# Three-layer decoder on one core: attention's transposes of q and k moved behind the slot's projection, retention's output sums moved to GpSimd

## The edit

In attention, TensorE's transpose of normalised q or k (`turn`) is issued after the projection that shares its slot instead of ahead of it, and ScalarE's `affine`, which reads it, comes after ScalarE's other work on the slot's projections. The rounding of the normalised output (`out_hi`) goes from VectorE to ScalarE. In retention, `out_sum` goes from VectorE to GpSimd; `turn_rstd` goes ahead of the values and scores of slot 9, and `normalise` from slot 10 to slot 9; the first gate projection goes from slot 14 to slot 10 and the second from 15 to 14; the two output projections swap banks. q_rot gets a buffer of its own instead of lying in `gate`. The rotation multiplies by the sines in place in PSUM and adds with two strided additions. The stack is loaded with three DMAs instead of six. The tables follow the new layout. w_mean lies in `low` and the roots in `veps`, which the cut leaves out.

```diff
@@ self_attention @@
+            def out_hi(hj, par, k):
+                act.wait_ge(s_on, 2 * (2 * hj + par) + k + 1)
+                cs = slice(2 * k, 2 * k + 2)
+                act.activation(oT_hi[:, cs], out[:, par, cs], ACT.Copy).then_inc(s_ohi, 1)
...
+                    if prev and s - 1 in R_SLOTS:
+                        out_hi(*before(hj, par), R_SLOTS.index(s - 1))
                     if proj:
                         n = after(hj, par)
-                        if s in TURN_SLOTS:
-                            affine(*n, TURN_SLOTS.index(s))
                         if s in QK_SLOTS:
                             raw(*n, QK_SLOTS.index(s))
                         if s in V_SLOTS:
                             value_hi(*n, V_SLOTS.index(s))
+                        if s in TURN_SLOTS:
+                            affine(*n, TURN_SLOTS.index(s))
...
-            def out_hi(hj, par, k):
-                dve.wait_ge(s_on, 2 * (2 * hj + par) + k + 1)
-                cs = slice(2 * k, 2 * k + 2)
-                dve.tensor_copy(oT_hi[:, cs], out[:, par, cs]).then_inc(s_ohi, 1)
...
-                    if prev and s - 1 in R_SLOTS:
-                        out_hi(*before(hj, par), R_SLOTS.index(s - 1))
...
-                    if proj and s in TURN_SLOTS:
-                        g = TURN_SLOTS.index(s)
-                        if g < 2:
-                            pe.wait_ge(s_var, 4 * n + 3 + g)
-                        elif g == 2:
-                            pe.wait_ge(s_vlo, 2 * n + 1)
-                        elif prev:
-                            pe.wait_ge(s_res, 2 * i - 1)
-                        else:
-                            pe.wait_ge(s_val, 4 * n + 2)
-                        turn(*nxt, g)
                     if proj and s in QK_SLOTS:
...
                         turn_rden(*before(hj, par), k)
+                    if proj and s in TURN_SLOTS:
+                        g = TURN_SLOTS.index(s)
+                        if g < 2:
+                            pe.wait_ge(s_var, 4 * n + 3 + g)
+                        elif g == 2:
+                            pe.wait_ge(s_vlo, 2 * n + 1)
+                        elif prev:
+                            pe.wait_ge(s_res, 2 * i - 1)
+                        else:
+                            pe.wait_ge(s_val, 4 * n + 2)
+                        turn(*nxt, g)
                     if (prev or s >= 4) and (here or s < 4):
@@ retention @@
-        qkT_hi = sb("qkT_hi", [P, 2, C, T], F32R)
-        qkT_lo = sb("qkT_lo", [P, 2, C, T], F32R)
+        qkT = sb("qkT", [P, 4, C, T], F32R)
+        qkT_hi, qkT_lo = qkT[:, 0::2], qkT[:, 1::2]
...
-        q_rot = gate[:].rearrange("p b c t -> p b (c t)").rearrange("p b (k d) -> p b k d", k=TT)
+        q_rot = sb("q_rot", [P, TT, D])
...
-        K_SLOTS, Q_SLOTS, V_SLOTS, U_SLOTS, GATE_SLOTS = (0, 2), (3, 5), (6, 8), (12, 13), (14, 15)
+        K_SLOTS, Q_SLOTS, V_SLOTS, U_SLOTS, GATE_SLOTS = (0, 2), (3, 5), (6, 8), (12, 13), (10, 14)
         X_SLOT, TURN_SLOTS = 1, (10, 11, 12, 13)
-        STACK = 16 * 6
+        STACK = 16 * 3
...
-                if r == 0:
-                    sp.wait_ge(s_qklo, 4 * n + 4)
                 if later or r >= 2:
                     sp.wait_ge(s_sc, 16 * n + C * (r - 1))
-                for kind, parts in enumerate(((qkT_hi, qkT_hi, qkT_lo), (qkT_hi, qkT_lo, qkT_hi))):
-                    for k, part in enumerate(parts):
-                        sp.dma_start(stack[S * k:S * (k + 1), kind, r % 2].bitcast(F32),
-                                     part[S * r:S * (r + 1), kind].bitcast(F32)).then_inc(s_stack[r], 16)
+                for k, parts in enumerate((qkT[:, 0::2], qkT[:, 0::3], qkT[:, 1:3])):
+                    if r == 0 and k == 0:
+                        sp.wait_ge(s_qkhi, 4 * n + 4)
+                    if r == 0 and k == 1:
+                        sp.wait_ge(s_qklo, 4 * n + 4)
+                    sp.dma_start(stack[S * k:S * (k + 1), :, r % 2].bitcast(F32),
+                                 parts[S * r:S * (r + 1)].bitcast(F32)).then_inc(s_stack[r], 16)
...
+            def out_sum(hj, par, k):
+
+                pool.wait_ge(s_rows, 8 * (2 * hj + par) + 7 + k)
+                cs = slice(2 * k, 2 * k + 2)
+                pool.tensor_tensor(ret[:, par, cs], ret[:, par, cs], low[:, cs], ALU.add).then_inc(s_ret, 1)
...
+                    if prev and s in (0, 2):
+                        out_sum(*before(hj, par), s // 2)
...
-                def table(k, copies):
-
-                    tab = (ktab if g < 2 else qtab)[:, t, k].unsqueeze(1).broadcast_to([P, HEADS, S // 2])
-                    return tab.unsqueeze(3).broadcast_to([P, HEADS, S // 2, 2]) if copies == 2 else tab
+                tab = ktab if g < 2 else qtab
+                cosines = tab[:, t, 0].unsqueeze(1).broadcast_to([P, HEADS, S // 2]).unsqueeze(3).broadcast_to([P, HEADS, S // 2, 2])
+                sines = tab[:, t, 1:3].rearrange("p k s -> p (k s)").unsqueeze(1).broadcast_to([P, HEADS, S])
                 def pairs(ap):
                     return ap[:].rearrange("p (h s two) -> p h s two", h=HEADS, two=2)
...
                     dve.wait_ge(s_k, 2 * n + t + 1)
                 else:
                     dve.wait_ge(s_q, 2 * n + t + 1)
-                    if prev and t == 0:
-                        dve.wait_ge(s_gated, 2 * n - 2)
-                turned = k_rot[:, t] if g < 2 else q_rot[:, par, t]
-                out, src, part = pairs(turned), pairs(PB[t]), pairs(rot)
-                dve.tensor_tensor(out, src, table(0, 2), ALU.mult)
-                if g or prev:
-                    dve.wait_ge(s_rot, 4 * n + g)
-                dve.tensor_tensor(part[:, :, :, 0], src[:, :, :, 1], table(1, 1), ALU.mult)
-                dve.tensor_tensor(part[:, :, :, 1], src[:, :, :, 0], table(2, 1), ALU.mult).then_inc(s_rp, 1)
+                turned = k_rot[:, t] if g < 2 else q_rot[:, t]
+                out, src = pairs(turned), pairs(PB[t])
+                dve.tensor_tensor(out, src, cosines, ALU.mult)
+                dve.tensor_tensor(heads(PB[t]), heads(PB[t]), sines, ALU.mult).then_inc(s_rp, 1)
                 if between is not None:
                     between()
                 dve.wait_ge(s_rp, 4 * n + g + 1)
-                dve.tensor_tensor(turned, turned, rot[:], ALU.add).then_inc(s_rot, 1)
+                dve.tensor_tensor(out[:, :, :, 0], src[:, :, :, 1], out[:, :, :, 0], ALU.add)
+                dve.tensor_tensor(out[:, :, :, 1], src[:, :, :, 0], out[:, :, :, 1], ALU.add).then_inc(s_rot, 1)
...
-            def out_sum(hj, par, k):
-
-                dve.wait_ge(s_rows, 8 * (2 * hj + par) + 7 + k)
-                cs = slice(2 * k, 2 * k + 2)
-                dve.tensor_tensor(ret[:, par, cs], ret[:, par, cs], low[:, cs], ALU.add).then_inc(s_ret, 1)
...
-                dve.tensor_tensor(y, PB[t][:], y, ALU.add).then_inc(s_res, 1)
+                dve.tensor_tensor(y, PB[1 - t][:], y, ALU.add).then_inc(s_res, 1)
...
-                    if prev and s == 10:
+                    if prev and s == 9:
...
-                    if prev and s in (0, 2):
-                        out_sum(*before(hj, par), s // 2)
...
-            def project(t, hi, lo, w, done):
-                split_product(pe, PB[t][:], parts(hi, lo, t), w_parts(w)).then_inc(done, 1)
+            def project(t, hi, lo, w, done, bank=None):
+                split_product(pe, PB[t if bank is None else bank][:], parts(hi, lo, t), w_parts(w)).then_inc(done, 1)
...
-                project(t, oT_hi, oT_lo, WO, s_u)
+                project(t, oT_hi, oT_lo, WO, s_u, 1 - t)
...
+                    if prev and s == 9:
+                        turn_rstd(*before(hj, par))
...
+                            if t == 0 and prev:
+                                pe.wait_ge(s_res, 2 * i - 2)
...
-                        if s == 9:
-                            turn_rstd(*b)
                         if s in U_SLOTS:
                             t = U_SLOTS.index(s)
-                            if proj:
+                            if proj and t == 0:
                                 pe.wait_ge(s_vlo, 2 * n + 2)
-                            elif here:
-                                pe.wait_ge(s_gate, 2 * i + t + 1)
+                            elif proj:
+                                pe.wait_ge(s_gate, 2 * n + 1)
                             else:
-                                pe.wait_ge(s_res, 2 * i - 3 + t)
+                                pe.wait_ge(s_res, 2 * i - 2)
+                                if here:
+                                    pe.wait_ge(s_gate, 2 * i + 2)
                             unite(*b, t)
                     if proj and s in GATE_SLOTS:
                         k = GATE_SLOTS.index(s)
-                        if prev:
-                            pe.wait_ge(s_res, 2 * i - 1 + k)
+                        if k == 0:
+                            pe.wait_ge(s_vlo, 2 * n + 1)
```

(50 more changed lines are left out.)

## The program it belongs to

```python
# x, ctx: (32, 256, 512) f32; 16 heads of 32
def attn(x):                                  # stage 1
    k, q, v = (heads(x @ W.T) for W in (Wk, Wq, Wv))
    k, q = ln(k) * kln_w + kln_b, ln(q) * qln_w + qln_b      # over each head's 32
    dot = einsum('bqhs,bkhs->bhqk', q, k) / sqrt(32)
    p = softmax(where(causal, -inf, dot))
    return merge(einsum('bhqk,bkhs->bqhs', p, v)) @ Wu.T
def retention(x, ctx):                        # stage 2
    q, k, v = heads(x @ W_Q), heads(ctx @ W_K), heads(ctx @ W_V)
    q, k = xpos(q), xpos(k, downscale=True)   # x * cos + rot(x) * sin
    ret = einsum(einsum(q, k) * decay_mask, v)
    ret = (ret - mean) / sqrt(var + 1e-5)     # per head
    return (merge(ret) * silu(x @ g_w.T + g_b)) @ out_w.T + out_b
x = layernorm(x + attn(x))
x = layernorm(x + retention(x, ctx))
x = layernorm(x + experts(x))                 # stage 3: 8 adapters, the best one is used
```

## Baseline

| | |
|---|---|
| Time, median of 3 runs | 4269.31 us (4263.92 to 4270.76) |
| Profiled execution | 4270.9 us, its span 4269.1 us |
| Busy over the span: TensorE, VectorE, ScalarE, GpSimd | 90%, 67%, 62%, 49% |
| Attention, stretch 60 to 1437 us: busy TensorE, VectorE, ScalarE, GpSimd | 1218.13, 1052.48, 985.87, 788.18 us of 1377 |
| Retention, stretch 1500 to 2900 us (with the change of stage): the same | 1295.79, 1064.05, 757.74, 654.40 us of 1400 |
| Experts, stretch 2960 to 4269 us: the same | 1213.90, 603.22, 809.58, 556.02 us of 1309 |
| Granted TensorE clock in the three stretches | 1.00, 0.99, 0.97 |

### Profiler output for the unedited kernel

One profiled execution on the slowest core, in us unless ns is written; L12 is line 12 of the kernel. 1 busy time (PEld: TensorE's weight loads), 2 busy tenths in 40 slices (PEclk: granted clock), 3 DMA queues, 4 the chain that ended last, 5 costly groups with the idle time before them and its releaser, 6 DMA issues. The chain is left out here.

```text
span 4269.1 us, 81625 instructions
## 1 busy us (share of the span) xinstructions
PE 3858.7 (90%) x25792; PEld 3368.8 (79%) x25792; DVE 2842.8 (67%) x5954; ACT 2646.1 (62%) x7280; POOL 2090.4 (49%) x2208
## 2 busy tenths in 40 slices
PE   5988888888888877999999999999859999999998
PEld 4777777777777766888888888888758888888887
DVE  4777777777777776777777777777744444444444
ACT  4777777777777764555555555555546666666665
POOL 4566555655565532544554544544534444444443
PEclk9999999999999998999999999999979999999999
DMA  3443444334433435445445445445411111111110
GB/s 107 108 99 88 91 109 109 88 88 107 114 89 88 100 77 156 106 106 133 106 106 132 107 104 131 108 103 131 100 75 38 44 37 37 37 37 42 37 44 33
DMA packets 150102, 379.20 MB, mean 89 GB/s; under 512 B 26068, under 2 KB 30804, under 8 KB 148244
## 3 DMA queue, kind: packets, MB, share of 16 engines
q1 hardware_dynamic: 150052, 378.58, 35.2%
HBM read 126.82 MB, written 50.86 MB: 42 GB/s over the span
## 5 line engine op out<-in xcount | busy, mean ns | idle before, releaser
L1693 DVE TENSOR_TENSOR e_diff<-e_recon_bank,e_xT 128x512 f32<-128x512 f32 x512 | 331.2, 686 | 594.8 <-PE e_recon_bank L47 589.0
L1645 ACT ACTIVATE e_diff<-e_diff,e_dcol 128x256 f32<-128x256 f32 x1024 | 508.5, 498 | 220.0 <-DVE e_diff L1693 220.0
L1018 ACT ACTIVATE r_sT_hi<-r_scores 128x384 fp32r<-128x384 f32 x512 | 251.8, 492 | 515.3 <-DVE r_scores L1132 513.6
L368 ACT ACTIVATE a_prob<-a_scores,a_nmax 128x256 f32<-128x256 f32 x512 | 242.8, 474 | 345.2 <-DVE a_nmax L448 342.5
L304 POOL TENSOR_TENSOR a_rstd<-a_var,a_power 128x16 f32<-128x16 f32 x128 | 386.3, 3018 | 10.0
L45 PE MATMUL a_proj<-a_w_hi,a_xt_hi 128*128 128x512 f32 x768 | 322.5, 420 | 62.5 <-DVE a_w_lo L555 33.1
L1608 POOL TENSOR_TENSOR e_h_hi<-e_h,e_ones 128x256 fp32r<-128x256 f32 x256 | 158.8, 620 | 415.9 <-ACT e_h L1638 415.9
L1132 DVE TENSOR_TENSOR r_scores<-r_scores,r_mtab 128x256 f32<-128x256 f32 x512 | 218.2, 426 | 204.5 <-PE r_scores L1304 201.6
L1141 DVE TENSOR_TENSOR r_sT_lo<-r_scores,r_sT_hi 128x384 fp32r<-128x384 f32 x512 | 281.2, 549 | 109.0 <-ACT r_sT_hi L1018 108.9
L45 PE MATMUL e_recon_bank<-e_h_hi,e_dec_hi 128*128 128x256 f32 x1024 | 294.0, 287 | 35.6 <-POOL e_h_lo L1610 35.6
L46 PE MATMUL a_proj<-a_w_lo,a_xt_hi 128*128 128x512 f32 x768 | 305.6, 398 | 0.0
(11 more groups left out here) (227 smaller groups left out, 13946.2 us busy)
## 6 DMA issues: line engine op xcount, KB each, us to landing
a_stack<-a_qkT SPq DMA_DIRECT2D x384, 256.0 KB, 5.1
r_stack<-r_qkT_hi SPq DMA_DIRECT2D x512, 128.0 KB, 2.4
r_xbuf<-x SPq DMA_DIRECT2D x65, 512.0 KB, 5.1
r_stack<-r_qkT_lo SPq DMA_DIRECT2D x256, 128.0 KB, 2.4
a_xt_raw<-xT SPq DMA_DIRECT2D x33, 512.0 KB, 7.7
r_ct_raw<-ctxT SPq DMA_DIRECT2D x33, 512.0 KB, 4.8
a_xtok<-x SPq DMA_DIRECT2D x32, 512.0 KB, 8.1
x<-a_x_sb SPq DMA_DIRECT2D x32, 512.0 KB, 5.8
```

The lines of the kernel that those rows point to most:

```text
L368: act.activation(prob[:, slot, 0:2 * P], SB[slot % 2][:, 0:2 * P], ACT.Exp, bias=nmax[:, slot, 1:2], accum_out=den[:, par, 1, h:h + 1])
L1018: act.activation(sT_hi[:, k], SB[k][:, 0:3 * P], ACT.Copy).then_inc(s_shi, 1)
L1645: last = act.activation(diff[:, k, c * T:(c + 1) * T], diff[:, k, c * T:(c + 1) * T], ACT.Square, bias=dcol[:, at:at + 1], accum_out=sq[:, ...
L1693: dve.tensor_tensor(diff[:, k], RB[k][:], xT[:, par, 2 * k:2 * k + 2].rearrange("p c t -> p (c t)"), ALU.subtract).then_inc(s_diff, 1)
```

## Expected

TensorE was taken to bound attention and retention, so time could fall only where it waits. From 4269 us, 80 for attention and 35 for retention gave 4154; the forecast said 4158 us, range 4105 to 4215.

## Timing with the edit

The kernel now needs 2.9% less time.

The changed kernel took 4144.47 us (median of 4 runs, 4141.18 to 4148.49) against 4269.09 us (median of 4); the ratio is 0.9711, with a 95% interval of 0.9694 to 0.9727. The prediction was 4158 us.

What follows compares the result with a forecast made beforehand.

Steps and rivals of the forecast that it cites:

- The projection covers the transposes' waits: Attention: the slot's projection, issued before the transpose of q or k, covers its waits; removes up to 110 us, 80 counted.
- The rounding on ScalarE is harmless: Attention: ScalarE takes two roundings a step from VectorE, about 0.63 us each; both engines have room.
- the prediction's strongest case for a loss: Attention: waits return in full elsewhere; two roundings delay exponentials 1.3 us in 32 steps; about 4310 us; chance slower 0.03.
- Retention gives 35 us: Retention: normalised output a slot earlier ends transposes' 30.4 us of waits; fewer VectorE sums shorten others; 35 us counted.
- The sums on GpSimd shorten the wait for the low scores: Retention: two sums a step leave VectorE (1.05 us each) for GpSimd (about 1.5), shortening some of 18.1 us waits.
- The rest keeps its cost: Rotation keeps about its cost, the stack's fewer DMAs ended no wait that counts, the experts stay as they are.

## Review

### Why the prediction was right, and where it was not

The main cause of the gain is the order in which TensorE issues attention's work. In the kernel before, it stood at the transposes of q and k for 80.1 us (variance) and 39.1 us (low part of v), up to 1.7 us each time, with a ready projection behind them. With the new order alone (with ScalarE's affine step moved back to match) the kernel took 4203.2 us for 4269.2, and attention 67.8 us less; with only the rounding moved to ScalarE it took 4262.9 us, and attention 8.6 us less. Together that is all of attention's 76.6 us.

- *The projection covers the transposes' waits, up to 110 us; 80 of it stays.* Right, at 76.6 us with the rounding. The 110 us were read from a stretch that ended 180 us before the stage did; over the whole stage it is 119.2 us, of which 4.1 are left. The prediction expected some to come back as waits for VectorE and ScalarE, as in the one for the normalised output. That one hardly grew (27.3 to 27.6 us); what came back is a new wait of 26.4 us, of the projections for ScalarE's affine step, which moved back with the transpose. TensorE is also busy 10 us longer, 6.4 of them in the first value matmul of a head (345 ns for 332).
- *The rounding on ScalarE is harmless.* Right: the kernel with it alone was 6 us faster, with 10.4 us less of the transposes' waits, and not 1.3 us a step slower, as the prediction's strongest case for a loss had it, by which the roundings would hold up the exponentials. That case also had the waits return in full; of 119.2 us some 26 came back.
- *Retention gives 35 us, most of it (30.4) from the normalised output arriving a slot earlier, the rest from a lighter VectorE.* It gave 50.4 us. The step that failed is the first: the wait, 35.1 us over the whole stage, was priced as if moving the normalisation up simply removed it. With that move alone the kernel took 4362.3 us, 93 us more than before. The slots behind it hold little for TensorE. In the step looked at, it stood dry for 1.18 and 1.65 us, and then its clock was 0.66 of full speed in the mean of 5 us, a part of them at the lower level of 1.2 GHz, where a 128x512 matmul took 0.63 us for 0.40. Over the stage 36.4 us more were idle and 60.0 us more were matmuls that ran longer. The move pays only with the gate projections moved, the first from slot 14 to slot 10, which the prediction left out of its sum altogether. With the gates put back into slots 14 and 15, and the output projections into their banks, the changed kernel took 4235.7 us for 4144.5; with the normalisation put back and the gate left in slot 10 it took 4170.2 us. So the early normalisation earns 25.8 us with the gates moved, and without them it costs more than the whole change to retention earns. The prediction's sum would have been the same for a change without the gates' move, and such a kernel took 4235.7 us, outside its range of 4105 to 4215: that the forecast came near is in this part luck.
- *The sums on GpSimd shorten the wait for the low scores.* Neither the size nor the way was right. Some 5 us of the 35 were meant for it (35 less 30.4), and with the sums moved alone the kernel took 4247.1 us, 22 us less, but that wait stayed (33.0 us for 32.3). What fell was TensorE's idle time elsewhere, 14.3 us in all, above all the wait for the normalised output (by 7.0 us) and the one for the low part of the transposed x (by 8.9 us), and its busy time, by 10.8 us. Which of VectorE's instructions made room was not separated, nor why TensorE was busy for less. In the changed kernel the wait for the low scores did fall, to 12.2 us, and it is 12.8 us with the normalisation put back; so neither the sums alone nor the early normalisation account for it. It comes with the moved gates, the rotation or the stack's loads, which were not tried apart. A sum took 1.30 us on GpSimd, not 1.5.
- *The rest keeps its cost.* Adding the gains of the three parts measured alone (66.0 for the order, 6.4 for the rounding, 22.1 for the sums) gives 4174.6 us for a kernel without the early normalisation; the measured 4170.2 us leaves about 4 us for the gates' move, the rotation and the stack's loads together, less than the 7 us by which the four runs of the changed kernel spread. They were not taken apart. That is a net figure: the wait for the low scores fell by some 20 us, and 16.6 us of waits for the low part of the context, which GpSimd makes, are new; with the gates put back they are gone. The experts took 4.6 us longer with none of their code changed; the same 4 to 5 us show in every run with the sums on GpSimd and in none without them. Why stays open.

The Trainium skill, in "TensorE: Matmul & The Clock Gate", section "A second HAM failure mode: psum-queue depth-cycling", tells of another kernel, one that goes through its PSUM banks in turn, in which short idle times between groups of matmuls come often enough for the clock to swing between its two levels, and says that falling and rising again is what costs throughput. This trace agrees on the swing, with another reason for the idle times, waits for VectorE: no single idle time in the gaps looked at was over 1.65 us, and 38.2 of the 92.2 us that retention lost with the gates put back (1452.79 for 1414.64 us busy) are TensorE's busy time.

### What to carry to other kernels

On an engine that works in order, put the operation that waits behind one that is ready, and read the next wait in the list to see what moved with it: here 119 us of waits fell to 4 and a new one of 26 us came. Before work is moved earlier on the engines that feed TensorE, look at what TensorE has to run in the slots behind it; if that is little, the dry spell can cost twice, once as idle time and once as a lower clock, as it did here, and a large ready projection placed there can be worth more than the wait that was removed. Parts of such a change must be tried in pairs: the same move was worth 26 us with its partner in place and cost 93 us alone.

### What was not expected of the hardware

VectorE's copy of 128x1024 elements within SBUF took 1.60 us in the kernel before and 0.68 us in the steps of the changed kernel where it stood free. Its busy time holds a wait that no list of waits shows. The kernel before, one step (GpSimd's bias add, then the copy):

```profile
2402.30 2.41 POOL L948 TENSOR_TENSOR r_xbuf<-r_xbuf,r_obias 128x1024 f32<-128x1024 f32 x1
...
2403.66 1.60 DVE L1151 COPY r_rsq<-r_root 128x1024 f32<-128x1024 f32 x1
```

and the changed kernel:

```profile
2431.21 2.41 POOL L951 TENSOR_TENSOR r_xbuf<-r_xbuf,r_obias 128x1024 f32<-128x1024 f32 x1
...
2433.71 0.68 DVE L1145 COPY r_rsq<-r_veps 128x1024 f32<-128x1024 f32 x1
```

With the sums alone moved, the copy reads the same source as before and starts later within the add:

```profile
2431.37 2.39 POOL L954 TENSOR_TENSOR r_xbuf<-r_xbuf,r_obias 128x1024 f32<-128x1024 f32 x1
...
2432.99 1.33 DVE L1153 COPY r_rsq<-r_root 128x1024 f32<-128x1024 f32 x1
```

Before, the copy began 1.36 us into GpSimd's add and ended 0.55 us after the add did (2405.26 for 2404.71 us); with the sums alone moved it began 1.62 us into the add and ended 0.56 us after it. In the changed kernel it began 0.09 us behind the add's end. So it is the add's end, and not the copy's start or its source, that sets when the copy is done. The Trainium skill, in "SBUF — State Buffer", section "Who interferes with whom", says that VectorE's two-port modes, into which a copy can go, and GpSimd share a pair of ports, that whichever starts first keeps it for its whole instruction, and that the other is blocked and not slowed. This trace agrees: 1.05 us of the 1.60 lie under GpSimd's add. The 0.55 us behind it are 0.13 us less than a free copy takes, so a small part of the copy passes under the add, or the add lets the ports go a little ahead of its recorded end.
